# Routing in two halves: nine whole steps from images 0 and 1 first, the second routing beside them

## The edit

The number of steps stays 39. With 2048 tokens known (images 0 and 1) each expert has some whole number of full steps, and at least KA = 9 of them exist over all experts. The new kernel routes those tokens first, and takes 9 whole steps from them, which read from a DRAM copy of the first rows (`xra`). Everything else, the left-over slots of the first half and all of the second half, is routed by a second pass, which is issued beside the first steps. In the first steps ScalarE normalises the tokens of images 2 and 3, adds the second layer's bias (`finish`) and evacuates the first four turned outputs. The row one-hots (OHR) and the expert buffers have memory of their own. The gates' exponentials stand behind the steps. Rows in DRAM are numbered by partition first, so the final read takes 4 KB runs. The diff, cut to its core:

```diff
+HT = TT // 2
+KA = -(-(T - E * (STEP - 1)) // STEP)
+QA = KA * STEP // P
...
         OUT = PR[:, 2:4, :]
         st3 = sb("st3", [P, B, 2, 6])
@@ -182,31 +190,33 @@
...
+        FIRST_OUT = 4
+        ONE_HOTS_AT = {3: (0,), 4: (1, 2, 3)}
...
+            return min(with_first(k) for k in range(KA, T // STEP + 1))
...
-            begun = (j + 3) // 2 if j < NPAIR - 3 else NPAIR // 2 + 3 * (j - NPAIR + 4) // 2
+            begun = (j + 8) // 2 if j < NPAIR - 3 else (NPAIR + 4) // 2 + 3 * (j - NPAIR + 4) // 2
-            return min(NPAIR, j + 3 if j >= 0 else 1)
+            if j < 0:
+                return 1
+            return min(NPAIR, j + 3) if j > KA - 3 else min(KA, j + 3)
...
-            return PS[:, 6 + j % 2, 0:STEP]
+            return PS[:, 6 if j < KA else 6 + j % 2, 0:STEP]
...
-            engine.dma_start(YIN[:, :, t0:t0 + PT // 2, :].rearrange("p c t n -> p c (t n)"),
-                             yr.rearrange("(p c t) n -> p c (t n)", c=2, t=TT)[:, :, t0 * C:(t0 + PT // 2) * C]
+            engine.dma_start(YIN[:, t0:t0 + PT // 2, :, :].rearrange("p t c n -> p (t c n)"),
+                             yr.rearrange("(p t) n -> p (t n)", t=2 * TT)[:, 2 * t0 * C:2 * (t0 + PT // 2) * C]
                              ).then_inc(y_in[2 * b + h], 16)
...
+            def store_rows(b):
                 sp.wait_ge(xn_done, PT * (b + 1))
-                sp.dma_start(xr[b * HW:(b + 1) * HW, :].rearrange("(i p) n -> p i n", p=P),
+                if b < B // 2:
+                    sp.dma_start(xra.rearrange("(p t) n -> p t n", t=HT)[:, b * PT:(b + 1) * PT, :],
+                                 XN[:, b * PT:(b + 1) * PT, :]).then_inc(first_rows_out[b], 16)
+                sp.dma_start(xr.rearrange("(p t) n -> p t n", t=TT)[:, b * PT:(b + 1) * PT, :],
                              XN[:, b * PT:(b + 1) * PT, :]).then_inc(rows_out[b], 16)
 
-            sp.wait_ge(steps_done, 2)
-            for j in range(NJ):
+            def take_expert(j):
+                if j == KA:
+                    sp.wait_ge(steps_done, 2)
                 if j >= NWE:
                     sp.wait_ge(yt_done, j - NWE + 1)
                 e = nc.values_load(ati[0:1, 0, j:j + 1], engines=(mybir.EngineType.SP,), min_val=0, max_val=E - 1,
-                                   skip_runtime_bounds_check_because="a minimum with E - 1 bounds it")
+                                   skip_runtime_bounds_check_because="a count of experts passed, or an expert's number")
                 sp.dma_start(WE[:, j % NWE, :], experts[:, bass.ds(e, 1), :].rearrange("p e n -> p (e n)")
                              ).then_inc(w_in[j % NWE], 16)
+
+            for b in range(B // 2):
+                store_rows(b)
+            sp.wait_ge(first_steps_done, 1)
+            for j in range(NWE):
+                take_expert(j)
+            for b in range(B // 2, B):
+                store_rows(b)
+            for j in range(NWE, NJ):
+                take_expert(j)
             for j in range(NR):
                 sp.wait_ge(y_out[j], 16 * ((NQ - 1 - j) // NR + 1))
             for b in range(B):
...
-            for b in range(B):
+            for b in range(B // 2):
                 token_variance(b)
+            for b in range(B // 2):
+                pool.wait_ge(first_rows_out[b], 16)
...
-            for q in range(SCATTERS_FROM):
+            for q in range(QA):
                 gather(q)
-            pool.wait_ge(scatter_ready, 1)
+            for q in range(2 * FIRST_OUT):
+                scatter(q)
+            for b in range(B):
+                pool.wait_ge(rows_out[b], 16)
+            pool.wait_ge(gather_ready, 2)
             pool.sem_inc(pool_held, 1)
-            for q in range(SCATTERS_FROM, NQ):
+            for q in range(QA, NQ):
                 gather(q)
-                if (q - SCATTERS_FROM) % 2 == 1:
-                    scatter((q - SCATTERS_FROM) // 2)
-            for q in range((NQ - SCATTERS_FROM) // 2, NQ):
+                if (q - QA) % 2 == 1:
+                    scatter(2 * FIRST_OUT + (q - QA) // 2)
+            for q in range(2 * FIRST_OUT + (NQ - QA) // 2, NQ):
...
             evacuate_tokens(0)
+            evacuate_tokens(1)
             relu3((3,))
-            evacuate_tokens(1)
-            token_scale(0)
-            evacuate_tokens(2)
-            for i in range(PT // 2):
-                evacuate_tokens(3, (i,))
-                token_norm(0, (2 * i, 2 * i + 1))
-            for b in range(1, B):
+            for b in range(B // 2):
                 token_scale(b)
                 token_norm(b)
-            act.wait_ge(gscale_done, 1)
-            nc.scalar.activation(gw[:, 3, :], gw[:, 2, :], ACT.Exp).then_inc(gexp_done, 1)
-            act.wait_ge(gscale_done, 2)
-            nc.scalar.activation(gw[:, 4, :], gw[:, 4, :], ACT.Ln).then_inc(gexp_done, 1)
-            act.wait_ge(gexp_done, 2)
-            nc.scalar.activation(gates[:, 0, :], gw[:, 4, :], ACT.Exp, scale=-1.0).then_inc(gates_done, 1)
-            for m in range(2 * TT // OHN):
-                act.wait_ge(oh_done, m + 1)
-                nc.scalar.activation(OHQ[:, m, 1, :, :, :], OHQ[:, m, 2, :, :, :], ACT.Copy, scale=prm_("row")).then_inc(ohp_done, 1)
+            evacuate_tokens(2)
+            evacuate_tokens(3)
+            for m in range(2):
+                rows_of_ones(m + 1, OHQ_A, m)
+            act.wait_ge(tvar_done, B // 2 + 1)
+            inverse_std(gw[:, 0, HT:TT], ts[:, 1, HT:TT], tstd_done)
             nc.scalar.preload_act_table_set("gelu_and_others")
 
...
-            act.wait_ge(steps_done, 2)
-            for b in range(B):
+            def finish(j):
+                act.wait_ge(y_done, j + 1)
+                nc.scalar.activation(YTA[:, j * STEP:(j + 1) * STEP], second_layer(j), ACT.Identity,
+                                     bias=part(j, "b2")).then_inc(yt_done, 1)
+
+            def turned_out(k):
+                act.wait_ge(to_done, k + 1)
+                nc.scalar.activation(YS[:, 2 * k:2 * k + 2, :].rearrange("p r n -> p (r n)"), OUT_T,
+                                     ACT.Copy).then_inc(ys_done, 1)
+
+            for b in range(B // 2):
                 act.wait_ge(rows_out[b], 16)
-            for k in range(turned_by(-1)):
-                turned(k)
+            turned(0)
             for j in range(NJ):
                 gelu(j)
+                if j < 4:
+                    token_norm(2 + j // 2, range(j % 2 * PT // 2, (j % 2 + 1) * PT // 2))
+                if 1 <= j <= KA:
+                    finish(j - 1)
+                for k in range(min(FIRST_OUT, turned_out_by(j - 1)), min(FIRST_OUT, turned_out_by(j))):
+                    turned_out(k)
+                for m in ONE_HOTS_AT.get(j, ()):
+                    rows_of_ones(2 + m + 1, OHQ_B, m)
                 for k in range(turned_by(j - 1), turned_by(j)):
+                    if k == NPAIR // 2:
+                        for b in range(B // 2, B):
+                            act.wait_ge(rows_out[b], 16)
                     turned(k)
 
+            nc.scalar.preload_act_table_set("natural_log_exp_and_others")
+            act.wait_ge(gscale_done, 1)
+            nc.scalar.activation(gw[:, 3, :], gw[:, 2, :], ACT.Exp).then_inc(gexp_done, 1)
+            act.wait_ge(gscale_done, 2)
+            nc.scalar.activation(gw[:, 4, :], gw[:, 4, :], ACT.Ln).then_inc(gexp_done, 1)
+            act.wait_ge(gexp_done, 2)
+            nc.scalar.activation(gates[:, 0, :], gw[:, 4, :], ACT.Exp, scale=-1.0).then_inc(gates_done, 1)
             act.wait_ge(gates_done, 2)
...
-            choose(0, 2 * PT)
-            token_stats(2)
-            choose(2 * PT, TT)
-            et = "p (e t) -> p t e"
-            nc.vector.tensor_tensor(mask16[:, :].rearrange(et, e=E), oh1, oh2, ALU.add).then_inc(mask_done, 1)
-            nc.vector.tensor_tensor(gw[:, 2, :], gw[:, 5, :], gw[:, 1, :], ALU.subtract).then_inc(gsub_done, 1)
-
-            token_stats(3)
+            choose(0, HT)
+            mark(0, HT)
+            residual(3)
+
             dve.wait_ge(rank_done, 1)
             dve.wait_ge(zeros_done, 2)
...
+            place(0, HT, places, first_half)
+            dve.wait_ge(wide_done, 1)
+            for i in range(2):
+                one_hots(i + 1, OHQ_A, i, 2 * i, 0, QA)
+            passed = ge[:, 0, 0:KA * E].rearrange("p (q e) -> p q e", e=E)
+            chain(nc.vector.tensor_tensor(passed, prm_("count")[:, 0:KA].unsqueeze(2).to_broadcast([P, KA, E]),
+                                          upto.unsqueeze(1).to_broadcast([P, KA, E]), ALU.is_gt))
+            chain(nc.vector.tensor_reduce(at[:, 1, 0:KA], passed, AX_X, ALU.add))
+            nc.vector.tensor_copy(ati[:, 0, 0:KA], at[:, 1, 0:KA]).then_inc(first_steps_done, 1)
+            destinations(1, 4, 0, QA)
+
+            token_stats(2)
+            token_stats(3)
+            s = slice(HT, TT)
+            me, ve, mo, vo = (st4[:, s, k] for k in (1, 2, 4, 5))
```

(175 more changed lines are left out.)

138 lines of the change are left out of this document (69 added, 69 removed).

## What the kernel has to compute

```python
# x: 4 images of 128 channels, 32 x 32
x = x + _L0_conv_ref(_ln_c(x), ...)        # four dilated dynamic 3x3 branches, three group norms
t = _to_tokens(x)                          # 4096 tokens of 128
...
gate_logits = x_flat @ gate_w.T            # the layer norm of t, 8 experts
topk_vals, topk_idx = jax.lax.top_k(gate_logits, 2)
topk_w = jax.nn.softmax(topk_vals, axis=-1)
comb = jnp.zeros((T, E)).at[jnp.arange(T)[:, None], topk_idx].add(topk_w)
for e in range(E):                         # 8 experts, hidden width 512
    h = jax.nn.gelu(x_flat @ w1[e].T + b1[e], approximate=False)
    y = h @ w2[e].T + b2[e]
    out = out + comb[:, e:e + 1] * y
x = _from_tokens(t + out, x)
```

## Baseline

| What | Value |
|---|---|
| median of 3 runs | 365.46 us (364.12 to 367.08) |
| the profiled execution: its time, its span | 366.87 us, 365.1 us |
| mean granted TensorE clock in it | 0.888 |
| busy: PE (matmul), ACT, DVE, POOL | 80%, 38%, 47%, 54% of the span |
| first step's first matmul | 177.65 us |
| last step's last matmul | 331.57 us |
| granted clock 150 to 170 us, 200 to 320 us, 340 to 365 us | 0.50, 1.00, 0.50 |

### Profiler output for the unedited kernel

How to read it: one execution, slowest core, us unless ns; L and a number is a source line. 1 busy time by engine, 2 the same in 40 slices (tenths; PEclk the granted TensorE clock), 3 DMA queues, 4 the chain that set the end, 5 groups by cost and what they waited for, 6 DMA issues and landing times.

```text
span 365.1 us, 4568 instructions
## 1 busy us (share of the span) xinstructions
PE 292.7 (80%) x1424; PEld 204.3 (56%) x1424; DVE 172.4 (47%) x400; ACT 139.7 (38%) x330; POOL 197.6 (54%) x200
## 2 busy tenths in 40 slices
PE   3969879887998976058499999999999999993054
PEld 1225525342343365045378888888888888883032
DVE  3660599999783688998001212111121132222076
ACT  3631312121001357952135455454544534441082
POOL 9300078796860043412765777777777767776100
PEclk9998999996899996556889999999999999998555
DMA  8100000000000000520816666665665656631594
GB/s 298 42 1 2 0 2 0 0 2 0 0 0 0 4 0 9 158 65 9 285 39 196 187 167 221 174 207 189 178 214 172 214 173 176 215 112 49 184 339 182
DMA packets 18087, 40.72 MB, mean 112 GB/s; under 512 B 3088, under 2 KB 7184, under 8 KB 18064
## 3 DMA queue, kind: packets, MB, share of 16 engines
q1 hardware_dynamic: 12448, 28.47, 23.6%
q0 software_dynamic: 4096, 8.40, 8.3%
q10 hardware_dynamic: 1520, 3.57, 2.8%
HBM read 32.04 MB, written 8.39 MB: 111 GB/s over the span
## 4 chain that ended last, share of the span: by engine, by line
PE 60%; DVE 22%; DMA 6%; issue 4%; ACT 4%; POOL 1%; SPq 1%; POOLq 0%; DVEq 0%; ACTq 0%
PE PS L1177 19%; PE PS L1186 19%; PE PS L1067 5%; DVE PRF L746 4%; PE PS L1019 3%; PE PS L1053 3%; DMA X<-x 3%; DMA SCR<-expert_rows 2%; PE PS L1114 2%; PE PS L1169 2%; PE PS L1197 2%; DVE PRF L972 2%; DVE FE L723 1%; PE PS L1009 1%; DVE SCR L895 1%
## 5 line engine op out<-in xcount | busy, mean ns | idle before, releaser
L608 ACT ACTIVATE MV<-PS,RX 128x256 f32<-128x256 f32 x156 | 61.1, 474 | 67.6 <-PE PS L1177 67.6
L461 POOL DMA_INDIRECT RX<-token_rows,dsti x64 | 61.2, 957 | 33.2 <-issue 30.2
L1177 PE MATMUL PS<-SCR,RX 128*128 x312 | 76.9, 391 | 2.9 <-DMA RX<-experts 2.8
L938 DVE TENSOR_SCALAR PRF<-PS,RX 128x256 f32 x39 | 18.9, 484 | 126.0 <-PE PS L1186 126.0
L468 POOL DMA_INDIRECT expert_rows<-RX,dsti x64 | 62.5, 976 | 23.9 <-issue 18.2
L414 POOL TENSOR_TENSOR PRF<-PRF 128x1024 f32<-128x1024 f32 x21 | 49.5, 2359 | 45.3 <-DVE PRF L746 43.7
L1186 PE MATMUL PS<-MV,RX 128*128 128x256 f32 x312 | 74.0, 380 | 0.0
L1177 PEld LDWEIGHTS PS<-SCR,RX 128*128 128x128 f32 x312 | 58.0, 196 | 10.2 <-issue 3.3
L1186 PEld LDWEIGHTS PS<-MV,RX 128*128 128x128 f32 x312 | 59.1, 191 | 8.0
L746 DVE TENSOR_TENSOR PRF<-RX,PS 128x512 f32<-128x512 f32 x66 | 41.7, 677 | 5.5 <-PE PS L1053 5.4
L1053 PE MATMUL PS<-FT,k 72*128 72x512 f16 x72 | 27.3, 402 | 5.2 <-DVE PRF L746 3.6
(11 more groups left out here) (183 smaller groups left out, 338.5 us busy)
## 6 DMA issues: line engine op xcount, KB each, us to landing
RX<-experts SPq DMA_DIRECT2D x39, 514.5 KB, 3.7
token_rows<-SCR SPq DMA_DIRECT2D x4, 512.0 KB, 3.2
SCR<-expert_rows SPq DMA_DIRECT2D x4, 512.0 KB, 9.4
SCR<-expert_rows ACTq DMA_DIRECT2D x4, 512.0 KB, 9.0
out<-PRF SPq DMA_DIRECT2D x8, 256.0 KB, 2.1
X<-x ACTq DMA_DIRECT2D x2, 512.0 KB, 6.4
X<-x SPq DMA_DIRECT2D x2, 512.0 KB, 8.3
RX<-token_rows,dsti POOLq DMA_INDIRECT x64, 2.6
```

Of the source, the lines that this page charges most:

```text
L461: nc.gpsimd.indirect_dma_start(GX[:, q % NR, :], None, xr, bass.IndirectOffsetOnAxis(ap=dsti[:, 1, q:q + 1].bitcast(U32), axis=0)).then_in ...
L608: last = nc.scalar.activation(GF[:, j % 2, c * STEP:(c + 1) * STEP], first_layer(j, c), ACT.Gelu, bias=part(j, "b1")[:, c:c + 1])
L938: nc.vector.tensor_scalar(YTA[:, bass.ds(s, STEP)], second_layer(j), part(j, "b2"), None, ALU.add).then_inc(yt_done, 1)
L1177: last = nc.tensor.matmul(first_layer(j, c), part(j, "w1")[:, c * P:(c + 1) * P], XTA[:, bass.ds(s, STEP)], start=True, stop=True)
```

## Timing with the edit

Run time went up by 1.2%.

The changed kernel took 371.06 us (median of 10 runs, 367.51 to 374.20), the kernel before 365.96 us (10 runs on the same chip, 364.12 to 367.24). The ratio is 1.0124 with a 95% interval of 1.0082 to 1.0165: slower by over 1%, outside the range of the prediction on its upper side. The ratios in this document leave the slowest executions of each kernel out; the medians hold them all.

What follows compares the result with a forecast made beforehand. The prediction took a serial chain of VectorE routing, then weights, to bound the kernel before the steps, and TensorE behind it. Terms: 15 - 11 + 1, about 5 us faster, 360.5 us, range 353 to 368.

Steps and rivals of the forecast that it cites:

- The lead of step 0: Start of the steps: with only half the tokens routed first, step 0 starts near 162 us, 15 us earlier.
- The way to step 4: Steps 0 to 3: ScalarE's added work makes them 4.5 to 5 us each; late weights start step 4 near 191 us.
- the marks of the second half: At step 0: TensorE waits 3 us for the second marks.
- cost about 3 us more: Around step 4: the second set of one-hots on ScalarE and 48 small matmuls cost about 3 us more.
- The lead of 3 to 4 us at step 9: At step 9: 3 to 4 us of the earlier start are left, before 30 steps at the old rate.
- From step 9 to the last matmul: Last 30 steps: old rate of 3.9 us each, with GpSimd's 102 remaining transfers fitting under them.
- The stretch behind the steps: End of the kernel: contiguous reads of expert rows may give 1 us; the gates' chain hides under the last scatters.
- The rival that was named, the half clock: First five steps: stopped TensorE falls to half clock, eight matmuls take 3.40 us, kernel 369 us; no separate chance given.

## Afterwards

### Why the prediction was wrong

The forecast was 360.5 us, 5 us faster; the changed kernel took 371.06 us, 5.1 us slower than the 365.96 us of the kernel before (ratio 1.0124, interval 1.0082 to 1.0165).

**The main cause.** The routing of images 2 and 3 was put beside the first steps, but its parts stand in the queues of engines that the steps need. Between steps 3 and 5 TensorE waited for ScalarE's last normalised rows, behind which the weights of step 4 were issued, and for ScalarE's one-hot rows; then it ran 48 one-hot products itself, 4.32 us. These two steps took 10.8 and 11.4 us instead of 3.9 us each. That is 14.4 us more, and more than the whole lead of 12.9 us with which step 0 had begun. The evidence: with the weights of steps 4 and 5 issued ahead of the last rows, and the second set of one-hot rows written by VectorE, the same kernel took 360.66 us against 365.72 us of the kernel before (ratio 0.9839, interval 0.9778 to 0.9899), and the two steps took 5.3 and 8.0 us. About 1.7 us of this are the clock: step 4's first layer took 1.89 us there, and 3.62 us in the changed kernel.

**The lead of step 0, forecast at 15 us: right, somewhat large.** Counted from the first matmul of the third convolution, which the change doesn't touch, step 0 began at 48.3 us in the changed kernel. In the kernel before it began at 62.3 us, and at 61.3 us in the kernel before with nothing changed but that the row one-hots and the expert buffers have tiles of their own (365.37 us, ratio 0.9989, interval 0.9945 to 1.0033), whose trace has that matmul at the same time as the changed kernel's (112.22 and 112.20 us). The lead was 13 to 14 us.

**The way to step 4: right.** Forecast were some 29 us from step 0 (162 us) to step 4 (191 us), because ScalarE normalises inside the steps and the weights are issued behind the last rows. The trace has 160.54 and 188.37 us, 27.8 us. The kernel with two tiles moved needs 17.9 us there, so 9.9 us of the lead were lost. One term had another cause than the forecast gave it: of the 3 us for which TensorE was to wait at step 0 for the marks of the second half, 2.97 us are there, but behind step 0's first layer, for a turned block that ScalarE wrote only after the GELU and four normalisations.

**The step that failed: "cost about 3 us more", the one-hots of step 4.** Step 4 to step 5 took 11.4 us (188.37 to 199.72 us) instead of 3.9 us, 7.5 us more. The terms in the trace: the 48 products took 4.32 us, longer by themselves than the whole term; TensorE waited 1.4 us for ScalarE's rows; and step 4's first layer, behind the wait of 2.23 us for the weights, took 3.62 us instead of 1.89 us, with a granted clock of 0.50 from 185 to 190 us. The products had not been costed from a row: in the kernel before 64 of them took about 8.2 us at the half clock, in time when TensorE had nothing else to do. Moved into a step, such work is paid in full.

**The lead of 3 to 4 us at step 9 was in truth a lag of 6.5 us** (104.7 against 98.2 us from the third convolution). The lead at step 4 was 3.0 us (79.2 against 76.2 us), where 6 us were forecast, since step 0's had been taken too large. To the 4.5 us that step 4 was mis-sized by, 2.0 us came from step 5 to step 9, a stretch that the forecast had at nothing. The first gather of the second routing's rows stands in GpSimd's order behind the eighth scatter, and this behind a block that ScalarE writes only in step 5. GpSimd stood still for 7.9 and 7.4 us, and TensorE waited 0.85 us for the rows of step 9 at the end of step 7. GpSimd's order in the changed kernel (start us, us, idle before and releaser):

```profile
195.28 0.97 POOL L498 DMA_INDIRECT expert_rows<-RX,dsti  x1 [7.94 <-ACT RX L650]
...
204.91 0.97 POOL L498 DMA_INDIRECT expert_rows<-RX,dsti  x1 [7.38 <-ACT RX L650]
...
207.45 0.99 POOL L491 DMA_INDIRECT RX<-token_rows,dsti  x1 [0.30 <-issue]
208.74 0.96 POOL L491 DMA_INDIRECT RX<-token_rows,dsti  x1 [0.30 <-issue]
```

The sum from the traces, changed kernel against the kernel with two tiles moved: 12.9 us of lead, less 3.0 us to step 3, 6.9 in step 3, 7.5 in step 4, 1.3 from step 5 to step 8 and 0.7 in step 8, gives -6.5 us. From step 9 to the last matmul both need the same, 115.8 and 115.7 us, as forecast. The stretch behind the steps became 1.6 us shorter (31.9 instead of 33.5 us), where 1 us was forecast. That leaves the changed kernel 5 us behind in these two traces, as in the medians; other pairs of traces of the two routings give 2.6 to 7.6 us.

**The rival that was named, the half clock, was real and the smaller part.** The forecast put 369 us on it. In the changed kernel's first trace three first layers, those of steps 0, 1 and 4, took 3.3 to 3.8 us instead of 1.9 us, two of which the kernel before has too (steps 0 and 1, 3.39 and 3.49 us). A second trace of the unaltered kernel had two more runs of matmuls partly at the half clock, 2.74 and 2.41 us. With idle matmuls in TensorE's waits of steps 3 and 4 the first layer of step 4 took 1.99 us, and the kernel 367.82 us (ratio 1.0077 to the kernel before, interval 1.0040 to 1.0114). It stayed slower than the kernel before, so the clock doesn't explain the outcome; its share, up to 3 us, isn't settled, since the interval overlaps that of the changed kernel (1.0082 to 1.0165). The Trainium skill, "TensorE: Matmul & The Clock Gate", section "What's actually happening", says that there are two rates only, 2.4 GHz and half of it, and that the number of matmuls at the slow one differs between runs of one kernel. The traces agree: stretches with a granted share of 0.50 and of 1.00, and for the same eight matmuls 1.89 us in one trace and 2.74 us in the other.

**The two repairs gave more together than one by one.** With the weights alone ahead of the rows the kernel took 367.60 us (1.0081), with the one-hot rows alone on VectorE 370.26 us (1.0140), with both 360.66 us (0.9839). The two waits follow each other between steps 3 and 4: when ScalarE's one-hot row was gone, the wait for the weights grew from 2.2 to 5.3 us; when the weights were early, 2.7 us of waiting for ScalarE stayed.

What stays open: what the late first gather of the second routing costs by itself, which was not tried; and the share of the clock in the median. The trace with both repairs, taken in the slowest of its four runs, points at the gather: it begins step 5 with a lead of 3.3 us over the old routing with two tiles moved, waits twice for gathered rows, begins step 9 with a lag of 0.3 us, and ends level with it at 247.4 us. So no trace shows where the 5 us lie by which the median of 360.66 us is below that of the kernel before.

### What to carry to other kernels

When idle-time work is moved beside a busy stage, cost every piece of it on the engine whose queue it enters, the cheap matmuls too, and write down what stands behind it in that queue: here a store ahead of a weight load, one-hot products ahead of the next step and a gather behind a late scatter turned a lead of 12.9 us into a lag of 6.5 us. When two waits follow each other in one stretch, take both away before judging either. Compare traces from a mark just ahead of the change: a single profiled run can be quick for reasons that lie elsewhere.

### What the runs showed that was not expected

The stretch ahead of the third convolution, whose code the change leaves alone, ended between 112.06 and 117.28 us in the seven traces beside that of the kernel before (115.31 us). That spread of 5 us is as large as the effect under study; in the changed kernel's second trace, with the latest end, the granted clock was 0.66 from 40 to 60 us and 0.74 from 80 to 100 us, and in its first 0.91 and 0.83. No run shows what set it.

Most of GpSimd's gathers took 0.94 to 1.12 us, but four took 1.62 to 1.74 us while VectorE was writing the second one-hots. GpSimd in the changed kernel:

```profile
174.36 1.70 POOL L491 DMA_INDIRECT RX<-first_token_rows,dsti  x1 [2.71 <-PE PS L1324]
176.37 1.73 POOL L491 DMA_INDIRECT RX<-first_token_rows,dsti  x1 [0.30 <-issue]
178.51 1.62 POOL L491 DMA_INDIRECT RX<-first_token_rows,dsti  x1 [0.42 <-issue]
180.44 1.74 POOL L491 DMA_INDIRECT RX<-first_token_rows,dsti  x1 [0.31 <-issue]
182.48 1.02 POOL L498 DMA_INDIRECT expert_rows<-RX,dsti  x1 [0.30 <-issue]
```

The Trainium skill, "GPSIMD Engine Reference", section 1 "Specifications", says that GpSimd shares its SBUF interfaces with VectorE and contends with VectorE instructions that have two SBUF inputs. The trace agrees in time: VectorE's one-hots, each from two SBUF tiles, ran from 173.6 to 181.8 us without a gap, and the scatter at 182.48 us took 1.02 us, near the 0.97 us of later ones. But beside VectorE's smaller operations on two SBUF tiles, from 168 to 170 us, a gather took 0.94 us. No run here took the one-hots away, so the cause is likely and not shown.
